# Six pieces of a layer norm at the 12th to the 32nd chunk of a graph instead of the 3rd to the 10th

### What is the reference?

```python
h = jnp.maximum(_layernorm(x, axis=-1), 0.0)
x = x + _L0_gnn_ref(h, adj, L0_gnn_U, L0_gnn_w_scale)

def _L0_gnn_ref(x, W, U, w_scale):
    Ws = 0.5 * (W + jnp.swapaxes(W, -1, -2))
    A = jax.nn.sigmoid(U @ U.T)
    K = Ws * A[None, :, :]
    deg = jnp.maximum(K.sum(axis=-1), EPS)
    d = jax.lax.rsqrt(deg)
    K = K * d[:, :, None] * d[:, None, :]
    return w_scale * jnp.einsum('bnm,bmc->bnc', K, x)
```

### What does the change do?

The constant `LN_AT` lists the chunks after which VectorE runs the six pieces: center the first half of the nodes (`moved`), its variance (`spread`), the same two for the second half, the reciprocal square root for both halves (`rsqrt`), and the scaling of both halves (`scaled`). Only their places in VectorE's order change.

```diff
-        LN_AT = (3, 4, 5, 6, 8, 10)
+        LN_AT = (12, 15, 19, 22, 25, 32)
```

### Where does the old version spend its time?

The page is one execution under the profiler, slowest core; times in us unless marked ns, Lnnn a source line. Parts: engine busy times, 40 slices in busy tenths (PEclk is TensorE's granted clock), DMA queues, the critical chain, the costliest instruction groups (busy, mean ns, idle before and its releaser), DMA issues. The chain is left out here.

```text
span 2517.3 us, 64968 instructions
## 1 busy us (share of the span) xinstructions
PE 2217.7 (88%) x26935; PEld 1773.9 (70%) x26935; DVE 1893.8 (75%) x4276; ACT 1452.5 (58%) x2842; POOL 470.3 (19%) x472
## 2 busy tenths in 40 slices
PE   4898888888887699999999999989989999999978
PEld 2576666666566487787787687787787788778758
DVE  5788787787785586886886886887788688588454
ACT  2876876786785372582483474375277267258214
POOL 1564564564560000100000000000000000010010
PEclk9898898898888799999899899999899899999986
DMA  5776776776666200620530350260170171061025
GB/s 148 222 228 181 234 217 190 221 229 192 211 196 224 100 2 26 209 70 18 161 126 1 122 182 2 89 215 1 40 255 10 35 235 35 18 208 54 1 79 142
DMA packets 210071, 323.03 MB, mean 128 GB/s; under 512 B 63346, under 2 KB 137202, under 8 KB 209778
## 3 DMA queue, kind: packets, MB, share of 16 engines
q1 hardware_dynamic: 209778, 318.88, 40.4%
HBM read 301.99 MB, written 16.84 MB: 127 GB/s over the span
## 5 line engine op out<-in xcount | busy, mean ns | idle before, releaser
L570 PE MATMUL acc<-vec,mat 128*128 128x130 f16 x4096 | 439.1, 225 | 30.6 <-DVE vec L1414 23.3
L572 PE MATMUL acc<-vec,mat 128*128 128x65 f16 x4096 | 425.7, 196 | 0.0
L570 PEld LDWEIGHTS acc<-vec,mat 128*128 128x128 f16 x4096 | 380.9, 100 | 35.4 <-DVE vec L1414 24.7
L572 PEld LDWEIGHTS acc<-vec,mat 128*128 128x128 f16 x4096 | 372.4, 100 | 5.9
L638 PE MATMUL acc<-cat,scr 128*128 128x130 f16 x2048 | 354.8, 220 | 15.6 <-DVE scr L1341 15.6
L638 PE MATMUL acc<-vec,scr 128*128 128x130 f16 x2048 | 354.3, 220 | 0.0
L638 PE MATMUL acc<-vec_d,cols 128*128 128x130 f16 x2048 | 354.1, 220 | 0.0
L879 ACT ACTIVATE scr<-cols,s2st 128x512 bf16<-128x512 f32 x512 | 328.1, 714 | 5.7 <-PE acc L638 4.2
L838 ACT ACTIVATE mat<-tp 128x512 f16<-128x512 f32 x365 | 216.2, 597 | 161.3 <-PE tp L554 160.4
L1235 DVE SCALAR_TENSOR_TENSOR mat<-tp,mat 128x512 f16<-128x512 f32 x365 | 248.2, 688 | 65.3 <-ACT mat L838 47.7
L1028 POOL TENSOR_TENSOR mat<-scr,mat 128x512 f16<-128x512 f32 (+3 forms) x214 | 239.5, 1122 | 247.9 <-ACT mat L800 247.6
(11 more groups left out here) (251 smaller groups left out, 4836.7 us busy)
## 6 DMA issues: line engine op xcount, KB each, us to landing
rows<-in_adj_dram SPq DMA_DIRECT2D x384, 512.0 KB, 4.9
cols<-in_adj_dram SPq DMA_DIRECT2D x96, 512.0 KB, 5.8
cols<-in_adj_dram SPq DMA_DIRECT2D x32, 384.0 KB, 5.5
rows<-in_adj_dram SPq DMA_DIRECT2D x32, 256.0 KB, 2.8
x_scratch<-xt SPq DMA_DIRECT2D x16, 512.0 KB, 3.4
v_scratch<-yred SPq DMA_DIRECT2D x8, 520.0 KB, 2.9
mat<-v_scratch SPq DMA_DIRECT2D x8, 520.0 KB, 5.8
cat<-in_x_dram SPq DMA_DIRECT2D x8, 512.0 KB, 4.4
```

The lines of the kernel that those rows point to most:

```text
L570: pe.matmul(a[:, o:o + 2 * D], mat[:, j, i, 0, :], vec[:, j, :], start=(j == 0), stop=False, skip_group_check=True)
L572: ins = pe.matmul(a[:, o:o + D], mat[:, j, i, 1, :], vec[:, j, 0:D], start=False, stop=(j == NB - 1), skip_group_check=True)
```

### How long did it take before?

| | |
|---|---|
| time, median of 3 runs | 2528.66 us (2522.89 to 2530.54) |
| profiled execution: time, span | 2519.09 us, 2517.3 us |
| mean granted TensorE clock | 0.915 of full speed |
| busy over the span: TensorE, VectorE, ScalarE, GpSimd | 88%, 75%, 58%, 19% |
| one graph of layer 0 (from its degree sum at 300.56 us to the next at 392.59 us) | 92.0 us |
| DMA | 323.03 MB, mean 128 GB/s |

### What was expected?

VectorE was taken to bound the early slice (18.47 of 20 us busy). Gaining 6.5 and paying 5 nets 1.5 us a graph, about 10 us over seven graphs: 2529 to 2518 us, range 2488 to 2545.

### What happened to the run time?

Change in run time: +0.38%.

The changed kernel takes 2536.07 us (median of 20 runs, 2529.2 to 2545.36) against 2526.03 us of the kernel before (20 runs beside them): a ratio of 1.0038 with a 95% interval of 1.0025 to 1.005, 10 us slower. The profiled execution has a span of 2534.3 us and a mean granted clock of 0.902.

The account below looks back on a forecast made before the run.

Parts of the forecast that it names:

- The early slice falls to what TensorE needs, 6.5 us gained a graph: Slice from 310 to 330 us: without the layer norm it falls from 20 us to TensorE's 13.34, about 6.5 us a graph.
- The pieces cost at the late chunks what they cost at the early ones, about 13 us: Chunks 12 to 32: the layer norm priced at its early durations, 7.8 us, square root 4.1, short statistics, about 13 us.
- The statistics find 4 us free and pay 4; the square root pays 1: Chunks 12 to 22: statistics of some 8 us meet about 4 free, pay 4; square root at chunk 25 pays 1.
- At chunk 32 ScalarE is full, so VectorE has room: Scaling at chunk 32: ScalarE is full there (19.97 and 19.65 of 20 us), VectorE has room; no cost was put on it.
- The other side: VectorE can't use its scattered gaps, 2546 us: Chunks 12 to 32: gaps shorter than a piece, VectorE bounds; 9 us paid against 6.5, about 2546 us; slower: chance 0.30.

### Why was the prediction wrong?

The prediction said 2518 us, faster, and gave a slower kernel a chance of 0.30; the kernel takes 2536.07 us, 10 us slower than before (ratio 1.0038, interval 1.0025 to 1.005). A graph gains 8.2 us up to chunk 10 and pays 10.2 behind it, where 6.5 and 5 had been forecast.

The main cause of the loss: at the late chunks the layer norm's operations on VectorE, other than reductions, share their time with GpSimd's subtractions and wait for them, so the layer norm of a graph takes 17.75 us of VectorE instead of 13.6. The last piece, the scaling behind chunk 32, is enough to decide the sign: it takes 3.12 us there instead of 1.21. With only that piece replaced by reductions of the same size, which don't wait (the scaling is left out), at the same place, a graph falls from 94.0 to 92.4 us and the kernel takes 2521.81 us, which can't be told from the kernel before (ratio 0.9997, interval 0.9978 to 1.0017). With all six late pieces made of reductions (the normalization is left out), filled up to the 13.6 us that they had, it takes 2515.21 us, and the same reductions at the early places 2520.88 us: at equal length and without waits the late places lose nothing. The longer waits turn the sign, but most of what is paid is not theirs: 5.35 of the 10.2 us are paid from chunk 18 to 28, where the pieces are no longer than they were before (8.56 against 8.73 us) and where the filled reductions pay more still (23.08 us for the stretch, against 22.36 in the changed kernel and 17.01 before).

Point by point:

- *The early slice falls to what TensorE needs, 6.5 us gained a graph.* The mechanism was right and the size too small: up to chunk 10 a graph gains 8.2 us, and TensorE is busy all 10.53 us of the stretch from chunk 4 to 10.
- *The pieces cost at the late chunks what they cost at the early ones, about 13 us.* This step failed. The durations were read where GpSimd was busy 8.77 of 20 us, and used where it was busy 13 to 15. A hint stood in the rows before: of two operations with two inputs and an output of 128x512 each, the one took 1181 ns on average and the other 683, so the length depended on something other than the size. The square root's 4.1 us held two waits too, of about 1 us each; it met two subtractions again and kept its length.
- *The statistics find 4 us free and pay 4; the square root pays 1.* Mis-sized: the stretches from chunk 10 to 28, which hold just these five pieces, pay 2.70 + 5.35 = 8.05 us. Of the 2.70 us, from chunk 10 to 18, 2.1 are longer waits for GpSimd (18.24 us against 16.14 with filled reductions). The 5.35, from chunk 18 to 28, are not: the three pieces there last 8.56 us, VectorE had 17.01 - 14.28 = 2.7 us free, and it is now busy 21.09 of 22.36 us. So the square root didn't fall where VectorE has room, and the 5.35 us alone exceed the 5 that all the late places were to cost. With the scaling moved to the very end of the graph, these five pieces, late, come out even with the kernel before (2525.16 against 2525.38 us).
- *At chunk 32 ScalarE is full, so VectorE has room.* This step failed too. The stretch that holds only the scaling grows by 2.13 us. From the sum of chunk 34 on, the rest of the graph takes 18.13 us in both kernels, with ScalarE busy 18.04 of them: a busy ScalarE has no store of work there that would hide VectorE's delay, since each chunk's next step on ScalarE waits for that chunk's product of VectorE (2.21 us at chunk 32, 0.35 before). Of the 2.13 us, 1.6 are the wait for GpSimd (32.06 to 30.44 us with reductions at the same place) and 0.5 remain with the place.
- *The other side: VectorE can't use its scattered gaps, 2546 us.* It named the right direction, and from chunk 18 to 28 VectorE does become the bound, as it said. By itself this doesn't make a loss: pieces of the same length that don't wait end faster than the kernel before. Whether it does depends on the length. With pieces of 10 us instead of 13.6, the late places cost 1.7 us a graph more than the early ones (2493.71 against 2485.6 us): up to chunk 10 they gain 3.9 us instead of 7.5, and pay 5.8 behind it instead of 7.2.

The replaced operations also no longer hold up GpSimd, and the runs don't separate that from VectorE's own waiting: the last piece's pair of GpSimd operations took 3.16 us beside the scalings and 2.72 beside the reductions.

The Trainium skill has this as a rule, on the page "SBUF — State Buffer", section "SBUF: two separate sides": VectorE and GpSimd share a pair of SBUF ports as an exclusive lock, which an instruction of VectorE with two SBUF inputs takes against one of GpSimd that reads SBUF (as does one in a 2-port mode), and the one that comes second is blocked until the other is done. The traces agree: 1511 ns for the two-input scaling and 678 to 686 ns for reductions among the same GpSimd operations. In which mode the small operations with one input ran that waited too, no run here shows.

### What carries over to other kernels?

Price a piece of work that is moved at the place where it will stand, not where it stood: if VectorE's operations read two operands from SBUF, look at how busy GpSimd is there, and keep such operations for times when it is idle. In these traces reductions didn't wait, and small operations with one operand did (0.17 us grew to 1.04). An operation whose mean is well above that of another of the same size (1181 against 683 ns) may be waiting, although the profile calls it busy. Compare the length of the pieces with the engine's free time stretch by stretch: 8.56 us of work where 2.7 us were free cost 5.35. And an engine that is full offers no slack to the others when it takes each chunk straight from them: here a delay then went through to the end.

### What did the hardware show that was not expected?

The turns cost both engines, but the layer norm explains only part of what GpSimd gained in busy time. It was busy 470.3 us over the span before and 492.1 after, with the same 472 instructions. With filled reductions in place of the layer norm's operations it was busy 461.8 us at the early places and 481.2 at the late ones. So the layer norm's turns account for about 9 and 11 us of it, and some 19 us of growth come with the move even where the layer norm doesn't wait; the cause of that stays open.

Taking every such wait out of the layer norm at its early places, with reductions that leave the normalization out and last about 10 us a graph, shortened the kernel by 40 us (2485.6 against 2525.38 us), though only 3.5 us a graph of its 13.6 had been waiting, by an estimate from these lengths; 4.0 us a graph were saved in the stretch that holds the pieces and 1.3 in the stretch behind it.
